# Query and result weights, first scores and paired halves in a two-layer transformer kernel on eight cores

## What was changed

- The first attention's two small bias columns (for keys and queries) signal a semaphore of their own and are loaded ahead of the first query weights; the sinks and the broadcast value bias keep the old one.
- The values of the first block and the queries of the second pair are projected behind the first unit's scores, and VectorE copies them behind that unit's maxima.
- The query weights come in 8 transfers of 256 KB, each with its semaphore, in place of 3 (1, 1 and 6 pieces).
- The 8 pieces of the results' weights are rounded and split by GpSimd in the odd units of the first 16, in place of ScalarE and VectorE.
- In "d_" and "h_" the four score tiles of a group are taken so that row halves alternate, each half into its own bank; in "h_" a score uses 64 rows in place of 128. In "d_" the value products alternate their column halves, and the sums are copied each group (256 columns), not every second (512).

```diff
-        wq_piece = lambda n: (wq, piece(n), wq_raw[:, piece(n)], wq_loaded[min(n, 2)], 16)
+        wq_piece = lambda n: (wq, piece(n), wq_raw[:, piece(n)], wq_loaded[n], 16)
...
-            if u % 2:
-                split_at[u] = len(split_parts)
-                wo_split.append(len(split_parts))
-                split_parts.append((wo, piece(u // 2), wo_raw[u // 2], w_wo, 6 * 16))
...
                 sp.dma_start(wk_raw, t["L0_attn_WkT"]).then_inc(wk_loaded, 16)
-                load_wq(0, 0, 1)
-                sp.dma_start(bk[:, :], t["L0_attn_bkT"]).then_inc(rows_loaded, 16)
-                sp.dma_start(bq[:, :], t["L0_attn_bqT"]).then_inc(rows_loaded, 16)
+                sp.dma_start(bk[:, :], t["L0_attn_bkT"]).then_inc(columns_loaded, 16)
+                sp.dma_start(bq[:, :], t["L0_attn_bqT"]).then_inc(columns_loaded, 16)
+                load_wq(0)
                 sp.dma_start(wv_raw, t["L0_attn_WvT"]).then_inc(wv_loaded, 16)
...
-                load_wq(1, 1, 2)
-                load_wq(2, 2, NP)
+                for n in range(1, NP):
+                    load_wq(n)
...
+                def wo_parts(n):
+                    if n == 0:
+                        pool.wait_ge(w_wo, 6 * 16)
+                    high, low = wo[0][:, piece(n)], wo[1][:, piece(n)]
+                    pool.tensor_copy(high, wo_raw[n]).then_inc(wo_rounded, 1)
+                    pool.wait_ge(wo_rounded, n + 1)
+                    pool.tensor_tensor(low, wo_raw[n], high.bitcast(F32), ALU.subtract).then_inc(wo_split, 1)
...
                     if 0 <= u - V_LAG < N:
                         early_split(u - V_LAG)
+                    if u < STEPS and u % 2:
+                        wo_parts(u // 2)
...
-                dve.wait_ge(rows_loaded, 4 * 16)
+                dve.wait_ge(columns_loaded, 2 * 16)
                 dve.tensor_scalar(bq[:, :], bq[:, :], SCALE, None, ALU.mult).then_inc(bq_scaled, 1)
...
-                split_weights(2)
                 q_copy(0, 0)
                 q_copy(0, 1)
                 dve.wait_ge(g.setup_done, 1)
+                dve.wait_ge(rows_loaded, 2 * 16)
                 split_sinks()
-                v_copy(0, 0)
-                v_copy(0, 1)
-                split_weights(3)
-                q_copy(1, 0)
+                split_weights(2)
...
+                    if u == 0:
+                        v_copy(0, 0)
+                        v_copy(0, 1)
+                        split_weights(3)
+                        q_copy(1, 0)
...
-                            pe.wait_ge(w_split, wo_split[pair] + 1)
+                            pe.wait_ge(wo_split, pair + 1)
...
-                pe.wait_ge(w_split, 3)
-                for n in (0, 1):
-                    project_v(0, n)
-                project_q(1, 0)
...
                     if u < N:
                         score(u)
+                    if u == 0:
+                        pe.wait_ge(w_split, 3)
+                        for n in (0, 1):
+                            project_v(0, n)
+                        project_q(1, 0)
...
-        SUM_GROUPS = 2 if kind == "paired" else 1
+        split = kind != "wide"
         def tile(n, k):
-            return (4 * (n // 2) + k, n % 2) if kind == "paired" else (2 * n + k // 2, k % 2)
+            return (2 * n + k % 2, k // 2) if split else (2 * n + k // 2, k % 2)
+        IN_TURN = (0, 2, 1, 3) if split else (0, 1, 2, 3)
+        def scores_of(n, k):
+            if split:
+                return p_s[:, 2 * (n % 2) + k // 2, k % 2 * 128:(k % 2 + 1) * 128]
+            return p_s[:, 2 * (n % 2) + 1, k * 128:(k + 1) * 128]
...
-                    for k in range(4):
+                    for k in IN_TURN:
                         b, half = tile(n, k)
-                        to = p_s[n % 2][:, k * 128:(k + 1) * 128]
-                        if kind == "paired":
-                            r = slice(64 * half, 64 * half + 64)
-                            ins = pe.matmul(to, qk[r, b * 128:(b + 1) * 128], keysT[r, b * 128:(b + 1) * 128], start=True, stop=True)
-                        else:
-                            ins = pe.matmul(to, qk[:, (2 * b + half) * 128:(2 * b + half + 1) * 128], kT[:, b * 128:(b + 1) * 128], start=True, stop=True)
-                    ins.then_inc(s_done, 1)
+                        r = slice(64 * half, 64 * half + 64) if split else slice(0, 128)
+                        of_rows = b if kind == "paired" else 2 * b + half
+                        ins = pe.matmul(scores_of(n, k), qk[r, of_rows * 128:(of_rows + 1) * 128], kT[r, b * 128:(b + 1) * 128], start=True, stop=True)
+                        if k % 2:
+                            ins.then_inc(s_done, 1)
...
-                        for k in range(4):
+                        for k in IN_TURN:
                             b, half = tile(n, k)
-                            first = k * 128 if kind == "paired" else k // 2 * 128
+                            first = k % 2 * 128
```

More of the change, by code:

```diff
@@ L231, in self_attention @@
         sem = lambda n: g.sem("a_" + n)
-        wk_loaded, wv_loaded, rows_loaded, w_wo = sem("wk_loaded"), sem("wv_loaded"), sem("rows_loaded"), sem("wo_loaded")
+        wk_loaded, wv_loaded, columns_loaded, rows_loaded, w_wo = sem("wk_loaded"), sem("wv_loaded"), sem("columns_loaded"), sem("rows_loaded"), sem("wo_loaded")
         w_rounded, w_split = sem("weights_rounded"), sem("weights_split")
-        wq_loaded, x_loaded = [sem(f"wq_loaded{k}") for k in (0, 1, 2)], [sem(f"x_loaded{k}") for k in range(X_RING)]
+        wo_rounded, wo_split = sem("wo_rounded"), sem("wo_split")
+        wq_loaded, x_loaded = [sem(f"wq_loaded{k}") for k in range(NP)], [sem(f"x_loaded{k}") for k in range(X_RING)]
         mask_zero, mask_ready, ones_ready, bq_scaled = (sem(n) for n in ("mask_zero", "mask_ready", "ones_ready", "bq_scaled"))
@@ L370, in self_attention @@
         piece = lambda n: slice(n * BANK, (n + 1) * BANK)
-        wq_piece = lambda n: (wq, piece(n), wq_raw[:, piece(n)], wq_loaded[min(n, 2)], 16)
+        wq_piece = lambda n: (wq, piece(n), wq_raw[:, piece(n)], wq_loaded[n], 16)
         split_parts = [(wk, piece(0), wk_raw, wk_loaded, 16), wq_piece(0), (wv, piece(0), wv_raw, wv_loaded, 16), wq_piece(1)]
-        split_at, wq_split, wo_split = {}, [1, 3], []
+        split_at, wq_split = {}, [1, 3]
         for u in range(STEPS):
@@ L393, in load_xT, with load_wq @@
                     sp.dma_start(xT_raw[:, blk % 2, :], t["x_turned"][blk]).then_inc(xT_loaded[blk % 2], 16)
-                def load_wq(k, first, end):
-                    at = slice(first * BANK, end * BANK)
-                    sp.dma_start(wq_raw[:, at], t["L0_attn_WqT"][:, at]).then_inc(wq_loaded[k], 16)
+                def load_wq(n):
+                    sp.dma_start(wq_raw[:, piece(n)], t["L0_attn_WqT"][:, piece(n)]).then_inc(wq_loaded[n], 16)
                 def load_early(n):
@@ L531, in _ @@
                         g.cross_weights.wait(pool)
-                        pool.wait_ge(w_wo, 6 * 16)
                     if 0 <= u - 1 < N:
@@ L1261, in cross_attention @@
         wk_rows = sb("wk_rows", [128, NH * DM]) if kind == "wide" else None
-        r0, r1, s0, s1, t0, t1, v0, v1 = g.banks([cfg.name + n for n in ("r0", "r1", "s0", "s1", "t0", "t1", "v0", "v1")], ctx)
-        p_s, p_t, p_v, p_y = [s0, s1], [t0, t1], [v0, v1], t0
-        ring = Ring(g, cfg.name + "ring", [r0, r1])
+        p_s = ctx.enter_context(nc.psum_tensor(cfg.name + "s", [128, 4, BANK], F32))
+        t0, t1, v0, v1 = g.banks([cfg.name + n for n in ("t0", "t1", "v0", "v1")], ctx)
+        p_t, p_v, p_y = [t0, t1], [v0, v1], t0
+        ring = Ring(g, cfg.name + "ring", [p_s[:, 0, :], p_s[:, 2, :]])
         norm = TokenNorm(g, cfg.name + "ln", ctx)
@@ L1398, in weigh @@
                     pe.wait_ge(probsT_ready, n + 1)
-                    need(pe, sum_ready, n // SUM_GROUPS - 1)
-                    bank = p_v[n // SUM_GROUPS % 2]
+                    need(pe, sum_ready, n - 1)
+                    bank = p_v[n % 2]
                     if kind == "wide":
@@ L1418, in _ @@
                         weigh(n - LAG - 1)
-                pe.wait_ge(sum_ready, GROUPS // SUM_GROUPS)
+                pe.wait_ge(sum_ready, GROUPS)
                 for c in range(OC):
@@ L1457, in exps @@
                     for k in range(4):
-                        ins = act.activation(probs[:, n % RING, k * 128:(k + 1) * 128], p_s[n % 2][:, k * 128:(k + 1) * 128], ACT.Exp,
+                        ins = act.activation(probs[:, n % RING, k * 128:(k + 1) * 128], scores_of(n, k), ACT.Exp,
                                              bias=shift[:, n % 2, k:k + 1], scale=cfg.scale, accum_out=sums[:, n % 2, k:k + 1])
@@ L1462, in sums_out @@
                 def sums_out(n):
[L1463 to L1466, removed]
+                    act.wait_ge(v_done, n + 1)
+                    width = 2 * sum_width
```

(10 more changed lines are left out.)

## What the kernel has to compute

```python
def L0_attn(x, Wq, bq, Wk, bk, Wv, bv, Wo, bo, sinks):   # 64 heads of 64, 8 key heads, 32 sequences of 128 tokens
    q = (x @ Wq.T + bq); k = (x @ Wk.T + bk); v = (x @ Wv.T + bv)      # reshaped to heads
    scores = einsum('bhqd,bhkd->bhqk', q, k) * 64 ** -0.5
    scores = where(causal_window_of_128, scores, -1e30)
    probs = softmax(concat([scores, sink], -1))[..., :-1]
    return einsum('bhqk,bhkd->bhqd', probs, v) @ Wo.T + bo

def mha(x, y, wq, wk, wv, ...):                          # 16 heads of 32; second of two is "d_", y = context, 64 wide
    a = softmax(einsum('bsc,bhtd->bhst', q, k) * 32 ** -0.5)
    o = einsum('bhst,bhtd->bhsd', a, v)

def L1_xattn(q, k, v, Wq, bq, Wk, bk, Wv, bv, Wo, bo):   # 16 heads of 8, keys and values = context, "h_"
    attn = softmax(einsum('bhqd,bhkd->bhqk', qh, kh) * 8 ** -0.5)
    return einsum('bhqk,bhkd->bhqd', attn, vh) @ Wo + bo
```

## Baseline

| what | us |
|---|---|
| median of 3 executions | 1604.07 (1602.73 to 1604.45) |
| profiled execution, its own time | 1602.28 |
| its span (slowest core, core 7) | 1600.5 |
| spans of the eight cores | 1579.0 to 1600.5 |
| PE, DVE, ACT, POOL busy, core 7 | 1439.5, 1051.1, 1088.9, 1044.9 |
| scores of "d_", first to last start | 1259.0 to 1306.9 |
| scores of "h_", first to last start | 1512.6 to 1545.0 |

### Profiler output for the unedited kernel

One profiled execution on the slowest core, in us unless ns is written; L12 is line 12 of the kernel. 1 busy time (PEld: TensorE's weight loads), 2 busy tenths in 40 slices (PEclk: granted clock), 3 DMA queues, 4 the chain that ended last, 5 costly groups with the idle time before them and its releaser, 6 DMA issues. The chain is left out here.

```text
span 1600.5 us, 60589 instructions; the slowest of 8 cores (1579.0 to 1600.5 us)
## 1 busy us (share of the span) xinstructions
PE 1439.5 (90%) x23188; PEld 1147.3 (72%) x23188; DVE 1051.1 (66%) x2984; ACT 1088.9 (68%) x5234; POOL 1044.9 (65%) x1543
## 2 busy tenths in 40 slices
PE   5789999999999999999999999995695996988693
PEld 4678888888888888888888888883383574878462
DVE  4677777777777777777777777773462342334455
ACT  3788888888888888888888888883271442323363
POOL 1468888888888888898888989898142122332130
PEclk8999999999999999999999999997897786898896
DMA  7000000000000000000000000001205300000000
GB/s 187 12 9 7 15 9 10 15 6 15 10 11 13 7 15 10 11 14 8 13 10 11 13 12 7 8 7 30 65 1 167 114 1 0 1 1 2 1 1 7
DMA packets 34127, 34.21 MB, mean 21 GB/s; under 512 B 6768, under 2 KB 29232, under 8 KB 33328
## 3 DMA queue, kind: packets, MB, share of 16 engines
q1 hardware_dynamic: 33840, 30.33, 7.1%
HBM read 25.86 MB, written 0.26 MB: 16 GB/s over the span
## 5 line engine op out<-in xcount | busy, mean ns | idle before, releaser
L561 ACT ACTIVATE room<-a_s,a_shift 128x129 f32<-128x129 f32 (+1 forms) x2048 | 679.6, 363 | 182.1 <-DVE a_shift L671 173.8
L516 POOL TENSOR_TENSOR room<-room,a_rden 128x516 f32<-128x516 f32 (+1 forms) x512 | 415.9, 833 | 147.0 <-DVE a_rden L677 144.6
L561 ACT ACTIVATION_READ_ACCUMULATOR room<-a_s,a_shift 128x1 f32 x2048 | 465.2, 227 | 0.0
L670 DVE TENSOR_REDUCE a_shift<-a_s 128x2 f32<-128x258 f32 x512 | 215.5, 421 | 141.9 <-PE a_s L851 137.8
L851 PE MATMUL a_s<-a_keys_queries 64*64 64x128 f32 (+1 forms) x8192 | 224.0, 248 | 0.0
L644 DVE TENSOR_TENSOR a_keys_queries<-a_work,a_bq 128x512 f32<-128x512 f32 x254 | 175.6, 691 | 56.4 <-PE a_work L787 53.3
L526 POOL TENSOR_TENSOR a_oT_l<-room,a_oT_h 128x256 fp32r<-128x256 f32 x256 | 186.5, 728 | 20.5
L851 PEld LDWEIGHTS a_s<-a_keys_queries 64*64 64x64 f32 x8192 | 195.4, 135 | 0.0
L787 PE MATMUL a_work<-a_xT_h,a_wq_h 128*128 128x256 f32 x508 | 163.2, 321 | 8.6 <-issue 8.6
L894 PE MATMUL a_po<-room,a_v 128*64 128x256 f32 x1024 | 167.0, 404 | 0.0
L684 DVE COPY room<-a_pt 128x512 f32<-128x512 f32 (+1 forms) x257 | 163.7, 637 | 2.1 <-PE a_pt L884 2.0
(11 more groups left out here) (447 smaller groups left out, 3152.7 us busy)
## 6 DMA issues: line engine op xcount, KB each, us to landing
a_early_v<-a_v SPq DMA_DIRECT2D x64, 64.0 KB, 2.1
a_xT_raw<-x_turned SPq DMA_DIRECT2D x16, 128.0 KB, 2.3
a_x<-x SPq DMA_DIRECT2D x16, 128.0 KB, 2.5
w_f_w<-L_ffn_w1T SPq DMA_DIRECT2D x1, 2048.0 KB, 10.2
w_f_w<-L_ffn_w3T SPq DMA_DIRECT2D x1, 2048.0 KB, 15.7
w_g_keys<-L_attn_keys SPq DMA_DIRECT2D x1, 2048.0 KB, 11.1
nx_all<-L_attn_WqT SPq DMA_DIRECT2D x1, 1536.0 KB, 12.3
room<-L_xattn_a_li_w SPq DMA_DIRECT2D x5, 256.0 KB, 7.0
```

Source lines behind the costliest of these rows:

```text
L516: ins = pool.tensor_tensor(tiles, tiles, rden[:, u % 2, seg:seg + 4].rearrange("p (h a) -> p h a", a=1).broadcast_to([128, 4, width]), ALU ...
L561: ins = act.activation(probs[:, u % P_RING, to:to + width], s[:, first:first + width], ACT.Exp, bias=shift[:, par, seg:seg + 1], accum_out ...
L670: dve.tensor_reduce(shift[:, par, at:at + 2], score_tiles(u, r, LATE_SINK, L_W), X_AXIS, ALU.max, negate=True)
```

## Forecast, written ahead of the run

It took three places as bounded differently: waits at the start, an engine chain in the first block's odd units, gapless TensorE in "d". 1 + 4 + 15 + 4 = 24 us off 1604, about 1580, told as 1582, range 1573 to 1594.

## Timing with the edit

New time over old: 0.9832, so faster.

The changed kernel takes 1577.87 us (1576.69 to 1579.77, 4 executions), the kernel before 1603.64 us beside it (1602.73 to 1604.45): a ratio of 0.9832, 95% interval 0.9804 to 0.9859, 25.8 us less.

The account below looks back on a forecast made before the run.

Parts of the forecast that it names:

- "d", forecast 15 us: Cross attention "d", TensorE without a gap: alternating halves saves 1.1 us a group over 16 groups, 17, less slow first groups: 15 us.
- the slow first groups: First groups of cross attention "d": the forecast took them off the 17 us gain there, leaving 15 us.
- First 16 units, forecast 4 us: First block, odd units: GpSimd takes over rounding and splitting the results' weights, 0.5 us for each of 8 pieces, 4 us.
- "h", forecast 4 us: Cross attention "h": alternating row halves of scores; ScalarE had only 8.2 us idle before the exponentials, half taken, 4 us.
- The start, forecast 1 us: Kernel start: first scores several us earlier, but ScalarE waits for the second block's x, so only 1 us counted.
- The reserve of 2 us for the clock: Forecast told as 1582 us, not about 1580, for a clock that may not hold in "d".
- The way to slower: Pairs don't overlap or half clock keeps "d" groups at 3.2 us, with GpSimd delays: about 1608 us; slower 0.03.
- Its other part: First block: GpSimd's two extra operations delay its divisions by 0.5 us in each of 8 units.

## Looking back

### Why the prediction was right, and where it missed

The forecast was 24 us less by four terms, told as 1582 us (1573 to 1594). The kernel went from 1603.64 to 1577.87 us. A score of "d" uses 64 of the array's 128 rows and a value product 64 of its 128 columns, and before the change all four tiles of a group used the same half. **The main cause is that in the cross attention "d" each group of four tiles now holds both halves of the array, and the halves run at the same time**: a group went from 3.16 to 2.12 us and "d" from 54.4 to 37.7 us on the mean core, 16.7 of its 24.3 us. The second is the splitting of the results' weights on GpSimd, 8.6 us.

- **"d", forecast 15 us: right, measured 16.7.** Its estimate was 0.6 us a group for the values and as much for the scores; both measured 0.5 us (values 1.20 to 0.69; scores and transposes together 1.96 to 1.43). The 0.6 came from two rows at different clocks, 1.27 us in "d" at a granted clock of 0.81 and 0.66 us in "h" at 1.00; at 0.81 eight such passes are busy 0.76 us. The forecast then took 2 us off for the slow first groups, and these gained too: the fifth group of core 7, at half clock, went from 4.95 to 3.25 us. Too much a group and too little for the first groups partly cancel, and that part is luck. That ScalarE's idle time would allow the gain held, as it fell from 22.5 to 7.5 us.
- **What makes the gain in "d".** With the cross attentions as before and all else changed the kernel took 1596.1 us. With the scores of a group on one half, and the banks and copies kept, they took 1.92 times the transposes beside them, where they take 1.13 times in the changed kernel and took 1.88 times before. No run put the values alone on one half; for them the cause is read from the starts of the passes, one every 132 ns before and a pair every 132 ns after. The forecast spoke of alternating halves, and that word was wrong: with the values, and then with all tiles, in the order half 0, half 0, half 1, half 1, the kernel took 1578.4 and 1576.9 us and the passes still began in pairs. What counts is that both halves are in the group. The Trainium skill, TensorEngine Tiling (Array Packing), under Key Properties, says that different tiles can load weights and multiply in parallel. The trace agrees: passes of different halves begin 7 ns apart in the changed kernel and 14 ns apart in the altered order, while those of one half follow at 132 ns.
- **First 16 units, forecast 4 us: the step that failed in size.** It took 0.5 us for each of 8 pieces; the runs show 8.6 / 8 = 1.1 us. Of the chain of rounding on ScalarE (0.69 us), splitting on VectorE (0.69 us), maxima and exponentials the first two stood nearly wholly in the way: in the middle of the stretch (5th to 9th division) four units, with two pieces, take 18.7 us after and 21.4 before, 1.35 us for each piece against 0.69 + 0.69 = 1.38. I had let half of it hide behind other waits, with no row that showed such a wait. With the pieces put back on ScalarE and VectorE, and all else as changed, the stretch took 78.9 us again.
- **"h", forecast 4 us, came to 2.3.** Its steady group gained 0.29 us, which over 16 groups would be 4.6, and then ScalarE ran without a gap (1.83 us a group). A part was given back at its head: in the first 10 us of "h" the granted clock was 0.79 to 0.80 before and 0.50 after on all cores, and the fifth group took 3.25 us in place of 2.11.
- **The start, forecast 1 us, came to -0.9.** The wait that the forecast named was there: the first scores came earlier (at 18.5 us in place of 21.0 on core 3, at 15.9 in place of 23.5 on core 7) and ScalarE then stood before the second block's x, 4.4 to 10.7 us. With that one transfer moved ahead the first division came at 27.6 us in place of 31.9, and the kernel took 1572.1 to 1576.3 us, which its time alone does not set apart from 1577.9. That the transfer lands later after the change is within the scatter of the cores (26.3 to 30.7 before, 26.3 to 32.3 after), so the sign of this term isn't shown. No gain is: in the six profiled executions with the new start and this transfer unmoved, the first division came at 31.4 to 32.5 us on the mean core, against 31.0 in the one of the kernel before.
- **The reserve of 2 us for the clock** was put on "d" and was needed behind it: the experts, the stretch behind "d", took 2.1 us longer on the mean core. The cause is the granted clock: on cores 0 and 1, with no stretch at 0.81, they took 130.3 to 130.6 us in both kernels, while on core 7 the clock came back from 0.81 to full only 8 us earlier for work that began 28 us earlier. With the cross attentions as before they took 136.9 us on the mean core, not 134.6, because on two cores the level of 0.81 lasted through them (144.9 and 147.0 us). Why the level begins and ends where it does is open.
- **The way to slower**, half clock in "d", didn't last in the changed kernel (10 us on core 7), but did in the one with the scores on one half: "d" took 62.6 us and the kernel 1603.6 us. It was a real danger, and I had given it little weight. Its other part, divisions delayed by GpSimd's two extra operations (0.61 and 1.29 us a piece), didn't come: the stretch of the units became shorter.

The terms that missed (4.6 us too little in the units, 1.7 too much in "h", 1.9 too much at the start, 1.7 too little in "d") partly cancel, and the experts took another 2.1. The total is better than its parts by luck.

### What to carry to other kernels

When an engine is busy without a gap and the same operation is half as long elsewhere in the kernel, the ratio of those two rows sizes the gain, if both are at the same granted clock. For such a gain give each group work for both halves of the array, in any order. When an operation is taken out of a chain in which each engine waits for the one before, start from its whole duration on every engine of the chain (1.38 us a piece here, of which 1.1 came off over the whole stretch), unless a row shows what it hides behind. Before work is moved earlier, look for the transfer that the next engine waits for, and move that too.

### What the runs showed of the hardware that I had not expected

- **Three levels of the granted clock.** Beside half (1.2 GHz) and full (2.4 GHz) the windows hold 0.81 for long stretches with TensorE busy throughout. From 1290 to 1300 us before, core 0 and core 2 of one die differ, both without a gap:

```profile
1290.00:1300.00 10.00, 10.00 (x77) 8.33 (x76) 5.46 (x16) 6.99 (x34) 4.16 (x4) 1.00 0.01 2
```

```profile
1290.00:1300.00 10.00, 10.00 (x65) 8.12 (x63) 4.88 (x14) 5.53 (x29) 3.33 (x4) 0.81 0.01 2
```

  The Trainium skill, TensorE: Matmul & The Clock Gate, Part 1, describes a peak-current limiter at 13/16 of the clock that takes a whole die. The level agrees, with 0.81 in the windows; that it takes the whole die doesn't, as core 0 ran at 1.00 here. In each of the eight profiled executions the level goes by pairs of cores (0 and 1, 2 and 3, 4 and 5, 6 and 7), and it shows in the experts: 130.3 to 132.6 us on pairs without it, 135.0 to 139.9 where it ends between 1370 and 1385 us, 144.8 to 147.0 where it lasts through them.
- **Half clock without a gap.** With the scores of "d" on one half and the values on both, the clock stayed at 0.50 from 1265 to 1295 us while TensorE was busy 10.00 us of each 10. It was 0.50 for 54 us on each of the eight cores. With neither on both halves it was 0.81 or 1.00 for most of "d", and with both, too. What decides it was not tried.
- **GpSimd slows a VectorE operation.** The low half of a piece of query weights took VectorE 0.68 to 0.69 us every time before. After, four of the eight took 1.20 to 1.26 us on every core, and these four are the ones that run beside an instruction of GpSimd, its subtraction of 128x256 (0.72 to 0.73 us); the others took 0.68 to 0.69. On core 7 one of them starts at 63.97 us beside a subtraction at 63.91. The Trainium skill, GPSIMD Engine Reference, Specifications, names contention with VectorE instructions that have two inputs in SBUF, as this one has. The trace agrees in these rows. It may cost part of what the move to GpSimd brings: with the results' weights back on ScalarE and VectorE no GpSimd instruction overlaps this operation on any core, and it takes 0.68 to 0.69 us again.
